# The first group's slicing among the experts' matmuls, a gelu bank and the slice states split by GpSimd, and two PSUM banks for the gate products

### What does this kernel compute?

```python
# first layer
x = x + elu(softmax(where(adj, e, -9e15)) @ Wh)
h = gelu(x @ W1[e] + b1[e])            # nine experts, 128 -> 512 -> 128
x = x + shared + sum_e mask[e] * (h @ W2[e] + b2[e])
# second layer
x = x + gelu(att(adj, leaky_relu(e)) @ (x_n @ W))
fx, xm = x_n @ W_fx.T, x_n @ W_x.T     # 8 heads of 64
sw = softmax(xm @ W_slice.T / temp)    # "slicing": 64 slices
U = (fx^T sw) / (sum sw + 1e-5)        # the slice states
z, xBC, dt = split(U @ in_w.T)         # z: the gate products
y = scan both ways over the 64 slices, D term, * silu(z), rms norm
x = x + (y @ out_w) spread over the tokens by sw, @ out_wT + out_b
```

### What was edited?

The slicing stages become functions that both blocks use, and those of group 0, with the start of group 1's second attention, go into the first block, among the experts of group 1. There they use banks 6 and 7. Bank 0 of each expert's four gelu banks is written once, in full, to SBUF, and GpSimd makes the bf16 part and the rest. The slice states are copied out by ScalarE and split by GpSimd, in both groups. The gate products `Z` take banks 2 and 3, and leave the ring of banks 4 and 5. The output weights (`P6`) are loaded and prepared in the second block. The matmul stage `Hot` at the start has 11 matmuls, before 12. All engines get a new order. The core of the diff:

```diff
-    "tensor": """Hot-12 A3-0 K1-0 A3-1 A4-0 A4-1 Hot-1 A6-0 A6-1 A7-0 A7-1 A8-0 A8-1 Hot-3 Warm-0 P0-0 Warm-1 K1-1 Warm-2
-        A14-0 A14-1 Hot-1 A15 Hot-2 H-0 A3' H-1 Y-0 H-2 A4' Y-1 A6' A18 A7' A19 A8' H-3 Y-2 H-4 Y-3 A14' H-5 A15'
-        Y-4 H-6 Y-5 H-7 Y-6 H-8 Y-7 H-0' Y-8 A18' H-1' Y-0' H-2' A19' Y-1' C3 H-3' C4 H-4' Y-2' H-5' Y-3' C6 Y-4'
-        C8 H-6' Y-5' H-7' Y-6' H-8' Y-7' C12 Y-8'""",
...
+    "tensor": """Hot-11 A3-0 K1-0 A3-1 A4-0 A4-1 Hot-1 A6-0 A6-1 A7-0 A7-1 A8-0 A8-1 Hot-3 Warm-0 P0-0 Warm-1 K1-1 Warm-2
+        A14-0 A14-1 Hot-1 A15 Hot-2 H-0 A3' H-1 A4' A6' H-2 Y-0 Y-1 A7' A18 A8' A19 H-3 Y-2 H-4 H-5 A14' Y-3 A15'
+        H-6 Y-4 Y-5 H-7 Y-6 H-8 Y-7 H-0' Y-8 A18' H-1' A19' Y-0' H-2' C3 H-3' Y-1' H-4' C4 Y-2' C6 C8 H-5' Y-3'
+        H-6' C12 Y-4' Fa-0 Y-5' Fa-1 H-7' Fb-0 Y-6' Ft-0 Fc-0 H-8' Fb-1 Ft-1 Fc-1 Fa-2 Y-7' Fa-3 Fb-2 Y-8' Fc-2
+        Ft-2 Fb-3 Fc-3 Ft-3 C3'""",
...
+LOGITS, VALUES, SUMS = (6, 0), (7, 1), (6, 2)
...
+    def Fc(g, t):
+        T = TPG * g + t
+        act.wait_ge(f.UT_ps, T + 1)
+        after(act, f.UT_lo, T)
+        act.copy(m.UT_wide[:], m.bank[VALUES[g]].rearrange("p (k c) -> p k c", c=P)).then_inc(f.UT_out, 1)
...
+    def Fc(g, t):
+        T = TPG * g + t
+        pool.wait_ge(f.UT_out, T + 1)
+        pool.tensor_copy(m.UT_hi[g][:, :, tok(t)], m.UT_wide[:]).then_inc(f.UT_hi, 1)
+        pool.wait_ge(f.UT_hi, T + 1)
+        pool.tensor_tensor(m.UT_lo[g][:, :, tok(t)], m.UT_wide[:], m.UT_hi[g][:, :, tok(t)],
+                           ALU.subtract).then_inc(f.UT_lo, 1)
...
+            def L(g, e):
+                unit = E9 * g + e
+                after(pool, u.y_ps, unit - 2)
+                pool.wait_ge(c.gelu, FFC * unit + 1)
+                pool.tensor_copy(m.g_hi[e % 3][:, 0, :], m.g_wide[:]).then_inc(p.pool_hi, 1)
+                pool.wait_ge(p.pool_hi, unit + 1)
+                pool.tensor_tensor(m.g_lo[e % 3][:, 0, :], m.g_wide[:], m.g_hi[e % 3][:, 0, :],
+                                   ALU.subtract).then_inc(p.pool_lo, 1)
 
...
                 for k in range(FFC):
                     after(act, c.hidden_ps, FFC * unit + k + 1)
                     bias = m.b1[:, e * FFC + k:e * FFC + k + 1]
+                    if k == 0:
+                        act.activation(m.g_wide[:], psH[0][:], ACT.Gelu, bias=bias).then_inc(c.gelu, 1)
+                        continue
                     act.activation(m.g_hi[e % 3][:, k, :], psH[k][:], ACT.Gelu, bias=bias)
                     act.activation(psH[k][:], psH[k][:], ACT.Gelu, bias=bias).then_inc(c.gelu, 1)
...
             def L(g, e):
                 unit = E9 * g + e
-                for k in range(FFC):
-                    after(dve, c.gelu, FFC * unit + k + 1)
+                for k in range(1, FFC):
+                    dve.wait_ge(c.gelu, FFC * unit + k + 1)
                     dve.tensor_tensor(m.g_lo[e % 3][:, k, :], psH[k][:], m.g_hi[e % 3][:, k, :],
                                       ALU.subtract).then_inc(p.lo, 1)
...
-RING_USES = CHUNKS + 1 + 2 * TPG
+RING_USES = CHUNKS + 1 + TPG
...
+    "tensor": """C4' X-0 DT C6' Z-0 Z-1 C8' X-1 X-2 Z-2 C12' X-3 Fa-0' Z-3 DA Fa-1' X-4 Fb-0' Fa-2' Sm-0 Fb-1' Sx-0 Fc-0'
+        Fa-3' Sm-1 Ft-0' Fc-1' Ft-1' Fb-2' Sx-1 Sx-2 Fc-2' Sm-2 Sx-3 Sb-0 Ft-2' Fb-3' Sb-1 Sc-0 Fc-3' Ft-3' Sm-3
+        Sc-1 DT' Sd-0 X-0' X-1' Sb-2 Se-0 X-2' Sd-1 Sc-2 Sg-0 X-3' X-4' Sb-3 Se-1 DA' Sd-2 Sc-3 Sg-1 Sm-0' Se-2
...
+    "sync": """P6-0 P6-1 P6-2 Ft-0 Ft-1 Ft-2 DA Cs P6-3 Db-0 Db-1 Db-2 Ft-3 Ft-0' Ft-1' Db-3 Cs' DA' Db-0' Db-1' Db-2'
+        Db-3' Sg-0 Ft-2' Ft-3' Sg-1 Sg-2 Sg-3 Sg-0' Sg-1' Sg-2' Sg-3'""",
...
+    b_z = bk[2:4]
...
                 UT_ready(g)
 
-                if t < 2:
-                    pe.wait_ge(s.xtok, T + 3)
-                else:
-                    pe.wait_ge(s.z, T - 1)
+                if t > 1:
+                    pe.wait_ge(m.z, T - 1)
+                elif g:
+                    pe.wait_ge(f.U, TILES)
+                    pe.wait_ge(f.swp, TILES)
                 for k in range(KT):
-                    last = three(ring(g, AT_Z + t)[:], m.UT_hi[g % 2][:, k, tok(t)], m.UT_lo[g % 2][:, k, tok(t)],
+                    last = three(pe, b_z[t % 2][:], m.UT_hi[g % 2][:, k, tok(t)], m.UT_lo[g % 2][:, k, tok(t)],
...
-            def Fc(g, t):
-                T = TPG * g + t
-                act.wait_ge(s.UT_ps, T + 1)
-                act.copy(m.UT_hi[g % 2][:, :, tok(t)], b_fx[:].rearrange("p (k c) -> p k c", c=P)).then_inc(s.UT_hi, 1)
...
-                act.activation(m.zs[t][:], ring(g, AT_Z + t)[:], ACT.Silu).then_inc(s.z, 1)
+                act.activation(m.zs[t][:], b_z[t % 2][:], ACT.Silu).then_inc(m.z, 1)
...
+            def P6(_g, k):
+                act.wait_ge(m.wo_in[k % 2], 16 * (k // 2) + 16)
+                act.activation(m.wo_stage[k % 2][:], m.wo_stage[k % 2][:], ACT.Copy,
+                               scale=m.norm_w[:, k:k + 1]).then_inc(w.scaled, 1)
+                act.wait_ge(w.scaled, k + 1)
+                act.copy(m.wo_hi[:, k, :], m.wo_stage[k % 2][:]).then_inc(w.wo_hi, 1)
...
-            def Fc(g, t):
-                T = TPG * g + t
-                dve.wait_ge(s.UT_hi, T + 1)
-                dve.tensor_tensor(m.UT_lo[g % 2][:, :, tok(t)], b_fx[:].rearrange("p (k c) -> p k c", c=P),
-                                  m.UT_hi[g % 2][:, :, tok(t)], ALU.subtract).then_inc(s.UT_lo, 1)
```

More of the change, by code:

```diff
@@ L244, in C3 @@
         after(pe, v.xlo, g)
-        if not last_group(g):
+        if last_group(g):
+            pe.wait_ge(m.gelu, FFC * E9 * GROUPS)
+        else:
             after(pe, m.b.biased, g + 2)
@@ new lines, in slicing_tensor, with early, Fa, Fb @@
+def slicing_tensor(pe, m):
+    f, v = m.f, m.v
+    def early(g, t):
+        return not g and t % 2 == 0
+    def Fa(g, t):
+        T = TPG * g + t
+        pe.wait_ge(v.xlo, g + 1)
+        if not T:
+            pe.wait_ge(m.w.weff, 3)
+            pe.wait_ge(m.w.wfx_lo, 1)
+        if early(g, t):
+            after(pe, f.swp, T)
+        else:
+            after(pe, f.em, T)
+        three(pe, m.bank[LOGITS[g]][:], m.h3hi[:, tok(T)], m.h3lo[:, tok(T)], m.weff_hi[:], m.weff_lo[:], True,
+              True).then_inc(f.lg_ps, 1)
+        if early(g, t) or t == 0:
+            after(pe, f.UT_out, T)
+        elif not g or t < 3:
+            pe.wait_ge(f.fx, T)
+        else:
+            pe.wait_ge(f.UT_out, T - 2)
+        three(pe, m.bank[VALUES[g]][:], m.h3hi[:, tok(T)], m.h3lo[:, tok(T)], m.wfx_hi[:], m.wfx_lo[:], True,
+              True).then_inc(f.fx_ps, 1)
+    def Fb(g, t):
+        T = TPG * g + t
+        pe.wait_ge(f.sw, T + 1)
+        pe.wait_ge(f.fx, T + 1)
+        if T == TPG:
+            pe.wait_ge(m.z, TPG)
+        if early(g, t):
+            pe.wait_ge(f.em, T + 2)
+            pe.wait_ge(f.fx, T + 2)
+        elif not g:
+            pe.wait_ge(f.swp, T)
+            pe.wait_ge(f.UT_out, T)
+        elif t == 1:
+            pe.wait_ge(f.U, T)
+        else:
+            pe.wait_ge(f.swp, T)
+        for h in range(HEADS):
+            for b in range(2):
+                rows = half_rows(b)
+                last = pe.matmul(m.bank[SUMS[g] + h // 4][rows, (h % 4) * HPW:(h % 4 + 1) * HPW], m.sw[t % 2][rows, h, :],
+                                 m.fx[t % 2][rows, h, :], start=True, stop=True)
+        last.then_inc(f.st_ps, 1)
+    def Fc(g, t):
+        T = TPG * g + t
+        pe.wait_ge(f.U, T + 1)
+        if g and t < 2:
+            pe.wait_ge(f.fx, T + 3)
+        elif g:
+            pe.wait_ge(f.UT_out, T)
+        for k in range(KT):
+            last = pe.transpose(m.bank[VALUES[g]][:, k * P:(k + 1) * P], m.U[t % 2][:, k * P:(k + 1) * P], m.ident[:])
+        last.then_inc(f.UT_ps, 1)
+    def Ft(g, t):
+        T = TPG * g + t
+        pe.wait_ge(f.U, T + 1)
+        if g and t == 0:
+            pe.wait_ge(f.U, T + 2)
+        elif g and t == 1:
+            pe.wait_ge(f.swp, T)
+        for k in range(KT):
+            last = pe.transpose(m.bank[SUMS[g]][:, k * P:(k + 1) * P],
+                                m.sw[t % 2][:, 2 * k:2 * k + 2, :].rearrange("p h g -> p (h g)"), m.ident[:])
+        last.then_inc(f.swT_ps, 1)
+    return dict(Fa=Fa, Fb=Fb, Fc=Fc, Ft=Ft)
@@ new lines, in slicing_scalar, with Fa, Fe, Ft @@
+def slicing_scalar(act, m):
+    f = m.f
+    def Fa(g, t):
+        T = TPG * g + t
+        act.wait_ge(f.fx_ps, T + 1)
+        after(act, f.st_ps, T - 1)
+        act.copy(m.fx[t % 2][:, :, 0:HP], by_head(m.bank[VALUES[g]])).then_inc(f.fx, 1)
+    def Fe(g, t):
+        T = TPG * g + t
+        act.wait_ge(f.em, T + 1)
+        act.activation(m.em[t % 2][:], m.em[t % 2][:], ACT.Exp).then_inc(f.ex, 1)
+    def Fc(g, t):
+        T = TPG * g + t
+        act.wait_ge(f.UT_ps, T + 1)
+        after(act, f.UT_lo, T)
+        act.copy(m.UT_wide[:], m.bank[VALUES[g]].rearrange("p (k c) -> p k c", c=P)).then_inc(f.UT_out, 1)
+    def Ft(g, t):
+        T = TPG * g + t
+        act.wait_ge(f.swT_ps, T + 1)
```

(150 more changed lines are left out.)

267 lines of the change are left out of this document (91 added, 176 removed).

### Where does the old version spend its time?

The page is one execution under the profiler, slowest core; times in us unless marked ns, Lnnn a source line. Parts: engine busy times, 40 slices in busy tenths (PEclk is TensorE's granted clock), DMA queues, the critical chain, the costliest instruction groups (busy, mean ns, idle before and its releaser), DMA issues. The chain is left out here.

```text
span 297.9 us, 7366 instructions; the slowest of 8 cores (294.7 to 297.9 us)
## 1 busy us (share of the span) xinstructions
PE 269.7 (91%) x2809; PEld 178.8 (60%) x2809; DVE 237.4 (80%) x599; ACT 200.8 (67%) x363; POOL 111.8 (38%) x127
## 2 busy tenths in 40 slices
PE   8987877989999999995886899999789999998995
PEld 3543665668677487773365455666545567756564
DVE  6799989979898677985878799869979978688720
ACT  2559899999999999994366566881334953233341
POOL 7339253416701003333452020841751645272400
PEclk9999999999999999999699999999999999999999
DMA  5884728002310002000002102083600017240020
GB/s 114 198 256 128 196 73 222 1 2 57 97 46 2 2 2 73 0 2 0 2 11 63 37 4 51 7 130 48 144 2 18 3 32 168 64 124 2 3 56 24
DMA packets 18587, 18.36 MB, mean 62 GB/s; under 512 B 11868, under 2 KB 14199, under 8 KB 18552
## 3 DMA queue, kind: packets, MB, share of 16 engines
q1 hardware_dynamic: 18552, 17.90, 25.1%
HBM read 14.94 MB, written 0.59 MB: 52 GB/s over the span
## 5 line engine op out<-in xcount | busy, mean ns | idle before, releaser
L824 DVE TENSOR_TENSOR g_lo<-banks,g_hi 128x512 bf16<-128x512 f32 x72 | 46.7, 684 | 10.3 <-ACT banks L718 10.0
L717 ACT ACTIVATE g_hi<-banks,b 128x512 bf16<-128x512 f32 x72 | 53.3, 741 | 1.3 <-PE banks L591 1.0
L718 ACT ACTIVATE banks<-banks,b 128x512 f32<-128x512 f32 x72 | 51.7, 718 | 0.0
L604 PE MATMUL banks<-w_hi,g_hi 128*128 128x128 bf16 x288 | 49.2, 219 | 1.5 <-DVE X L840 0.9
L606 PE MATMUL banks<-w_hi,g_lo 128*128 128x128 bf16 x288 | 49.2, 219 | 0.0
L605 PE MATMUL banks<-w_lo,g_hi 128*128 128x128 bf16 x288 | 49.2, 219 | 0.0
L589 PE MATMUL banks<-h2hi,w_hi 128*128 128x512 bf16 x72 | 27.3, 380 | 5.4 <-DVE g_lo L824 5.4
L604 PEld LDWEIGHTS banks<-w_hi,g_hi 128*128 128x128 bf16 x288 | 28.2, 98 | 3.9 <-issue 1.7
L605 PEld LDWEIGHTS banks<-w_lo,g_hi 128*128 128x128 bf16 x288 | 28.2, 98 | 1.3
L606 PEld LDWEIGHTS banks<-w_hi,g_lo 128*128 128x128 bf16 x288 | 28.2, 98 | 0.0
L591 PE MATMUL banks<-h2hi,w_lo 128*128 128x512 bf16 x72 | 27.3, 379 | 0.0
(11 more groups left out here) (299 smaller groups left out, 704.3 us busy)
## 6 DMA issues: line engine op xcount, KB each, us to landing
dA_rows<-dA_dram SPq DMA_DIRECT2D x16, 256.0 KB, 4.7
w_stage<-in_experts SPq DMA_DIRECT2D x7, 512.0 KB, 5.6
inw_stage<-in_in_wT SPq DMA_DIRECT2D x4, 584.0 KB, 6.0
swT<-swp SPq DMA_DIRECT2D x32, 64.0 KB, 2.3
w_stage<-in_experts SPq DMA_DIRECT2D x4, 256.0 KB, 5.6
wo_stage<-in_hy_outT SPq DMA_DIRECT2D x4, 256.0 KB, 4.6
out_x<-X SPq DMA_DIRECT2D x8, 64.0 KB, 1.7
X<-in_x SPq DMA_DIRECT2D x2, 128.0 KB, 2.4
```

What stands on the lines that cost most here:

```text
L604: pe.matmul(out, m.g_hi[e % 3][:, k, tok(t)], m.w_hi[:, e, d], start=(k == 0), stop=False)
L717: act.activation(m.g_hi[e % 3][:, k, :], psH[k][:], ACT.Gelu, bias=bias)
L718: act.activation(psH[k][:], psH[k][:], ACT.Gelu, bias=bias).then_inc(c.gelu, 1)
L824: dve.tensor_tensor(m.g_lo[e % 3][:, k, :], psH[k][:], m.g_hi[e % 3][:, k, :], ALU.subtract).then_inc(p.lo, 1)
```

### What were the times without the change?

| | |
|---|---|
| time, median of 3 runs (lowest to highest) | 298.35 us (298.2 to 299.69) |
| profiled execution: its own time / span of the slowest core | 299.62 us / 297.9 us |
| spans of the 8 cores | 294.7 to 297.9 us |
| TensorE busy | 269.7 us, 91% |
| VectorE busy | 237.4 us, 80% |
| ScalarE busy | 200.8 us, 67% |
| GpSimd busy | 111.8 us, 38% |
| mean granted TensorE clock, slowest core | 0.988 |

### What was expected?

TensorE was taken to bound the kernel, with ScalarE beside it while the experts run. The terms 12.5 - 3 - 3.3 - 1 + 1 gave about 6 us saved, so 292.2 us, between 285.5 and 299.0.

### Did it help?

Run time went up by 2.9%.

The changed kernel took 308.28 us (median), the kernel before 298.58 us beside it: a ratio of 1.0291 (95% interval 1.0222 to 1.036), slower by about 9 us.

The account below looks back on a forecast made before the run.

Parts of the forecast that it names:

- Some 12.5 us can be had in the stretch of the slicing: From the experts' end through the first group's slicing: TensorE's idle time and lost clock, some 12.5 us, can be had.
- ScalarE comes out lighter, so TensorE stays fed in the experts: In the experts: ScalarE loses 13 and about 5 us, gains 10 and perhaps four 1.3 us loads; some 3 us lighter.
- GpSimd's new pair fits in a unit: In the experts: GpSimd's two new steps, some 2 x 1.04 us, fit in a unit, which takes ScalarE 5.8 us.
- The last tiles' chain leaves 3 us idle and the pause between the phases 3.3 us: Behind the last expert: the last two tiles' chain costs about 3 us idle, and the pause between phases stays, 3.3 us.
- The clock may dip again, 1 us: In the stretch where the change acts: another dip of the granted clock takes back 1 us of the gain.
- Later, GpSimd's slower split and VectorE's relief cancel, and Z in its own banks gives 1 us: After that stretch: GpSimd's slower slice-state split and VectorE's relief roughly cancel; Z in its own banks gives perhaps 1 us.
- The strongest way to the other side: Inside the experts: new order and GpSimd steps stall TensorE 0.5 us in 18 units, 9 us, 301.2 us; slower: chance 0.17.

### Why was the prediction wrong?

The forecast was 292.2 us, 6 us faster; the kernel was 9 us slower, outside the range.

The main cause of the outcome: what the change gained up to the second half of the kernel was lost again there, and more. The second group's slicing starts 14 us later than before (its first row maxima at 182.8 us, before at 168.8, on core 7), and so meets the first group's scans on VectorE. In VectorE's order the first scans now stand ahead of two of the second group's four slice states `U`, before ahead of one. TensorE waits 3.2 us for the third `U`, and its clock falls to half for 6.8 us on the slowest core. VectorE is busy 38.9 of the 45 us from 190 to 235 us, 19 us of them on end without a gap. It was nearly as full before (38.0 us): new is what stands in its queue, not how much.

The size: from the first wide projection of the first group's slice states to the first projection of the second's the slowest core took 60.6 us, before 43.3. About 8 of these 17.3 us are work that moved there. The other 9.3 are lost, 5.4 as idle time of TensorE and some 4 as half clock. With the first group's scans cut to a quarter of their columns, and nothing else changed, that wait fell from 3.2 to 0.7 us, and the ratio to the kernel before from 1.029 to 1.013, which is 5 us. With 28 matmuls of 128x512 without use put into TensorE's waits the ratio was 1.016 at unchanged VectorE work, so a part of the loss is clock; this rests on two of four runs, as in the others one core alone came 6 us later. The two parts overlap, since shorter scans remove the long dip too, and are not added. How much the kernel before would gain from shorter scans was not tried, so VectorE's share in the difference of the two kernels is not measured, and the remaining 1.3% stays open.

Step by step:

- *Some 12.5 us can be had in the stretch of the slicing.* Too much. The forecast kept 12.5 - 3 - 3.3 - 1, about 5 us, of this stretch. The first wide projection of group 0's slice states began 12.8 us sooner on core 0 and 7.7 us on the slowest core, but 6.7 us of TensorE's work, most of it of the second group's attention and slicing, had stood ahead of it and now lies behind. That leaves 6 us on core 0, as forecast, and 1 us on the slowest core, where the clock dipped more often.
- *ScalarE comes out lighter, so TensorE stays fed in the experts.* Right for ScalarE, busy 15.8 of 20 us from 100 us on, before 19.9, and nearly so for TensorE, busy 18.6 of them, before 19.3. With the gelu bank given back to it and to VectorE the kernel took 317.7 and 318.4 us.
- *GpSimd's new pair fits in a unit.* Right: 0.61 + 1.16 us each, and ScalarE waited for it once, 1.2 us.
- *The last tiles' chain leaves 3 us idle and the pause between the phases 3.3 us.* Right for the chain, 1.06 + 0.93 + 1.22 = 3.2 us on core 0; the pause was shorter, 1.8 us.
- *The clock may dip again, 1 us.* This term was far too small. On the slowest core the clock was at half for 3.4 us at 9, 142 and 162 us each and for 6.8 us at 210 us, 17 us that cost up to 8.5; before once, 6.8 us at 140 us, up to 3.4. So some 5 of this core's 8.6 us are clock, which TensorE's busy time bears out, 274.5 us against 269.7 for one matmul less. No other core had the dip at 9 us, and core 0, with 6.8 us at half in either kernel, lost 3.9 us without it. Filling TensorE's waits gave 1.3% back, 4 us, in two of four runs. The Trainium skill, page "TensorE: Matmul & The Clock Gate", section "What's actually happening", says that the clock follows how busy the array has been; the trace agrees, as the 6.8 us dip was gone from every core where the waits were filled.
- *Later, GpSimd's slower split and VectorE's relief cancel, and Z in its own banks gives 1 us.* This is the step that failed. The second half of the kernel was taken as it was, plus 1 us of gain, while its order is new on every engine; measured between the two projections above, it lost 9.3 us, through the wait for `U` behind the scans, several of 0.7 to 0.8 us and the half clock. The two banks are not Z's own: the second group's slice sums use banks 2 and 3, so all four Z stand ahead of those sums. Undoing that does not help: with Z back in the ring and placed later the ratio rose to 1.054. Nor does undoing the split: with the slice states divided by ScalarE and VectorE again it was 1.037.
- *The strongest way to the other side* was put inside the experts, 0.5 us in each of 18 units, 9 us. The side was right and the place wrong: the waits there grew by 1.7 us. TensorE's waits for the gelu's low part were 3.5 us from 28 to 60 us, before 2.9, and 1.7 us from 60 to 110 us, before 0.6.

That the second group's attention now comes late does not explain the loss: with it left out of both, the changed kernel's ratio was 1.019 and that of the one before 0.9965, so most of the distance stayed, and so did the 3.2 us wait. Moving the first scans behind two slicing steps did not help (1.0395), as another wait of 3.9 us opened; so that place in the order alone is not the culprit. GpSimd's lengthening of VectorE's instructions is a small part: with the slice states split by ScalarE and VectorE the first scans and the two instructions behind them took 4.6 us, in the changed kernel 6.3, and the wait for `U` was still 2.5 us. An order that starts group 1 sooner on all engines was tried once, took 336 us through stalls of its own, and leaves open whether a good one exists.

### What carries over to other kernels?

When work is moved into a gap, follow what had filled that gap before, and read the stretch it will meet in its new place: the engine that is full there (here VectorE, 38 of 45 us even before) sets the price, not the one that had room where the work was taken from. Ask what each result that another engine waits for will stand behind in that queue. When two landmarks are compared, count the work that crossed them: 7.7 us sooner was 1 us gained here. A wait of 3 us on TensorE costs more than itself if the clock falls with it, and the slowest core decides. A change of one place in one engine's order tends to open a wait elsewhere; taking work off the suspected engine is the cleaner test.

### What did the runs show of the hardware?

GpSimd's work lengthens some of VectorE's. The product `K` (128x512 f32, both inputs in SBUF) takes 691 ns alone. In the kernel before two of its eight took 1.41 us, in the changed one five took 1.41 to 1.53 us, those beside a GpSimd subtraction or product that reads SBUF. A scan (128x512 f32, both inputs in SBUF) takes 1.19 to 1.22 us alone. The first two took 1.92 and 1.99 us in the changed kernel and 1.56 and 1.99 in the one before, each time beside GpSimd's products and, in the changed kernel, its subtraction. `U`, with one input in PSUM, took 691 to 692 ns in all cases, overlapped or not. Its rows in the changed kernel (shortest, median, longest):

```profile
L1759 DVE TENSOR_TENSOR K<-comb,Gm x8: 691/1414/1532, 207.4 to 288.8; 128x512 f32<-128x512 f32 x8
```

```profile
L571 DVE TENSOR_TENSOR U<-banks,rs x8: 691/691/692, 132.1 to 219.7; 128x512 f32<-128x512 f32 x8
```

The Trainium skill, page "SBUF — State Buffer", section "Who interferes with whom", has it that a VectorE instruction with two SBUF inputs contends with a GpSimd instruction that reads SBUF, and one with a single SBUF input, outside the two-port modes, does not. The traces agree: 1.41 us for `K` beside GpSimd, 0.69 us for `U`.
